# Second attention of an audio tower: q, k and v as products in three parts of rounded operands

**Profiler page.** One profiled execution on the slowest core, in us unless ns is written; L12 is line 12 of the kernel. 1 busy time (PEld: TensorE's weight loads), 2 busy tenths in 40 slices (PEclk: granted clock), 3 DMA queues, 4 the chain that ended last, 5 costly groups with the idle time before them and its releaser, 6 DMA issues. The chain is left out here.

```text
span 1191.2 us, 22447 instructions
## 1 busy us (share of the span) xinstructions
PE 1071.0 (90%) x9410; PEld 868.4 (73%) x9410; DVE 814.1 (68%) x1570; ACT 472.9 (40%) x750; POOL 198.6 (17%) x171
## 2 busy tenths in 40 slices
PE   6799989989899999999999998789979889559997
PEld 4688866767555669788796977667747667459997
DVE  6877768868667755338465569989867777447674
ACT  3565553565322224123040241111137655236664
POOL 1101112300511100000000022344430102311111
PEclk9899999989999999999999999999988898679999
DMA  8860004000000000000000001000030000429992
GB/s 291 253 203 2 2 19 201 1 1 1 1 1 1 1 1 1 2 1 2 1 2 1 1 2 45 1 1 1 1 142 2 1 2 14 152 81 343 347 347 108
DMA packets 29077, 76.81 MB, mean 64 GB/s; under 512 B 5411, under 2 KB 22116, under 8 KB 23346
## 3 DMA queue, kind: packets, MB, share of 16 engines
q1 hardware_dynamic: 26274, 72.32, 16.8%
q0 software_dynamic: 2704, 3.06, 0.8%
HBM read 57.93 MB, written 18.40 MB: 64 GB/s over the span
## 5 line engine op out<-in xcount | busy, mean ns | idle before, releaser
L747 POOL TENSOR_TENSOR var_eps<-moments,c_eps 92x4 f32<-92x4 f32 x31 | 8.0, 257 | 618.7 <-DVE mean L1895 618.6
L1373 PE MATMUL ps<-work,w2a 128*128 128x368 f32 x256 | 80.3, 473 | 3.6 <-issue 3.6
L1373 PEld LDWEIGHTS ps<-work,w2a 128*128 128x128 f32 x256 | 48.3, 190 | 33.6 <-issue 4.2
L1904 DVE TENSOR_TENSOR h<-h,ps 92x1024 f32<-92x1024 f32 x20 | 24.3, 1215 | 52.5 <-PE ps L1385 24.2
L1562 ACT ACTIVATE work<-work 92x736 f32<-92x736 f32 x64 | 52.4, 819 | 18.6 <-DVE work L2056 18.4
L1002 PE MATMUL ps<-ident,work 92*92 92x92 f32 x512 | 52.5, 259 | 7.6 <-ACT work L1562 5.6
L1591 ACT COPY work<-ps 92x736 f32<-92x736 f32 x64 | 46.8, 770 | 31.2 <-PE ps L1002 30.8
L1413 PE MATMUL ps<-wf,work 128*92 128x256 f32 x192 | 48.3, 394 | 10.9 <-DVE h L2458 10.1
L1002 PEld LDWEIGHTS ps<-ident,work 92*92 92x92 f32 x512 | 45.7, 133 | 16.5 <-issue 7.7
L1214 PE MATMUL ps<-xT,wf 128*128 128x368 f32 x144 | 51.0, 496 | 0.0
L1413 PEld LDWEIGHTS ps<-wf,work 128*92 128x92 f32 x192 | 29.3, 163 | 26.7 <-issue 17.9
(11 more groups left out here) (344 smaller groups left out, 2776.2 us busy)
## 6 DMA issues: line engine op xcount, KB each, us to landing
w2a<-in_W SPq DMA_DIRECT2D x18, 1024.0 KB, 7.5
sorted_x<-zrow SPq DMA_DIRECT2D x108, 130.0 KB, 3.0
w<-in_W SPq DMA_DIRECT2D x10, 1024.0 KB, 6.1
wf<-in_W SPq DMA_DIRECT2D x10, 1024.0 KB, 8.0
w2a<-in_w2a SPq DMA_DIRECT2D x1, 4096.0 KB, 12.1
w2a<-in_w SPq DMA_DIRECT2D x2, 1280.0 KB, 5.3
work<-sorted_x SPq DMA_DIRECT2D x19, 130.0 KB, 4.9
wf<-in_wf SPq DMA_DIRECT2D x1, 2316.5 KB
```

Of the source, the lines that this page charges most:

```text
L1373: last = pe.matmul(pb[:, m, 0:CH], wt[:, j, m * P:(m + 1) * P], a2_uv[:, b, j, :], start=(b == 0 and j == 0), stop=(b == 1 and j == 7))
```

**Old kernel.**

| | before |
|---|---|
| median of three runs | 1192.7 us |
| profiled execution, its own time | 1192.98 us |
| its span in the trace | 1191.2 us |
| TensorE busy | 1071.0 us (90%) |
| VectorE busy | 814.1 us (68%) |
| ScalarE busy | 472.9 us (40%) |
| GpSimd busy | 198.6 us (17%) |

**Computes.**

```python
h = h + _L1_attn_ref(_layernorm(h), Wqkv, bqkv, Wln, bln)

def _L1_attn_ref(x, Wqkv, bqkv, Wln, bln):
    qkv = x @ Wqkv + bqkv                       # (1472 rows x 256) @ (256 x 768)
    q, k, v = jnp.split(qkv, 3, axis=2)
    q = q - q.mean(axis=2, keepdims=True)
    k = k - k.mean(axis=2, keepdims=True)
    q2, k2 = q * q, k * k
    q2 = _l2norm(q2 / (q2.sum(axis=2, keepdims=True) + 1e-7), axis=-1)
    k2 = _l2norm(k2 / (k2.sum(axis=2, keepdims=True) + 1e-7), axis=-2)
    kv = jnp.einsum('bnc,bnd->bcd', k2, v)
    t2 = jnp.einsum('bnc,bcd->bnd', q2, kv) / math.sqrt(N)
    return (v + t2) @ Wln + bln
```

**Modification.** The products q, k and v of `attn1` are now made in three parts, as those of `attn0`. ScalarE rounds the weights (128 x 1536) into `uT_high` in `ffn0` after the second chunk's `xT`, ahead of the scaling of the next chunk; VectorE makes their rest in place of the weights in the third chunk of `ffn0`, ahead of the square `kk`. ScalarE's copies to `xT` of the four chunks become copies to `xT_high`, and VectorE makes `xT_low` of each (`low_part`), the first within `ffn0`, the others at fixed places of its order in `attn1`. The slot of a turned chunk is now released by VectorE. The product with `w_ln` is as it was.

```diff
-        w_qkv, w_ln = view(w1, 0, KB, 3 * D), view(w1, 1536, KB, D)
+        w_ln = view(w1, 1536, KB, D)
+        qkv_at = [uT_high[:, 0:KB * 3 * D], w1_parts[:, 0:KB * 3 * D]]
+        w_qkv = [t.rearrange("p (k n) -> p k n", k=KB) for t in qkv_at]
...
+        def next_in_parts(u):
+            last = UNROLL - 1
+            return (Where.stage in ("tok", "attn0", "attn2") or Where.stage == "ffn0" and u == last
+                    or Where.stage == "attn1" and u < last)
...  TensorE, attn1
+            pe.wait_ge(qkv_low, 1)
...
-                    done(rows_by_w(pb, xT[:, u % 2], w_qkv[:, :, part * D:(part + 1) * D]), (n, u))
+                    for g in range(G):
+                        last = in_parts(flat(pb, G * D)[0:T, g * D:(g + 1) * D],
+                                        lambda a, kb: (xT_high, xT_low)[a][:, u % 2, kb, g * T:(g + 1) * T],
+                                        lambda b, kb: w_qkv[b][:, kb, part * D:(part + 1) * D])
+                    done(last, (n, u))
...  ScalarE, next_xT
-                if Where.stage in ("tok", "attn0", "attn2"):
+                if next_in_parts(u):
                     sc.copy(xT_high[:, b].bitcast(F32R), pb[:, :, 0:CH]).then_inc(x_high.up(), 1)
                 else:
                     free(sc.copy(xT[:, b], pb[:, :, 0:CH]), ("xT", u))
...  ScalarE, ffn0
                     next_xT(u)
-                    slots.emptied(sc, ("xT", u))
+                    if u == 1:
+                        weights(sc, "attn1")
+                        sc.copy(qkv_at[0].bitcast(F32R), w1[:, 0:KB * 3 * D]).then_inc(qkv_high, 1)
                     if u + 1 < UNROLL:
+                        slots.emptied(sc, ("xT", u))
                         scaled(coming(u)[1])
...  VectorE, ffn0
+            def qkv_parts():
+                v.wait_ge(qkv_high, 1)
+                v.tensor_tensor(qkv_at[1].bitcast(F32R), w1[:, 0:KB * 3 * D], qkv_at[0],
+                                ALU.subtract).then_inc(qkv_low, 1)
...
                     if u > 0:
                         next_norm(u)
+                    if u == 2:
+                        qkv_parts()
                     slots.emptied(v, ("k", u))
                     v.tensor_tensor(kk, f0_relu, f0_relu, ALU.mult).then_inc(k_act.up(), 1)
+                    if u + 1 == UNROLL:
+                        low_part(u)
                     slots.emptied(v, ("xT", u))
...  VectorE, attn1
                 brought(1, 0)
+                low_part(0)
                 statistics_of(1, 0)
...
                 brought(1, 1)
+                low_part(1)
                 statistics_of(1, 1)
...
                     values(u + 2)
+                    if u == 0:
+                        low_part(2)
```

More of the change, by code:

```diff
@@ L505, in tower @@
         w0_low = signal("w0_low", tok=2)
-        x_high = signal("x_high", tok=1, attn0=4, attn2=3)
+        x_high = signal("x_high", tok=1, attn0=4, ffn0=1, attn1=3, attn2=3)
         uv_high, uv_low = sem("uv_high"), sem("uv_low")
+        qkv_high, qkv_low = sem("qkv_high"), sem("qkv_low")
         q_masked = sem("q_masked")
@@ L1932, in low_part @@
                 b = coming(u)[1]
-                v.wait_ge(x_high.sem, x_high.at(1 if Where.stage == "tok" else u + 1))
+                v.wait_ge(x_high.sem, x_high.at(1 if Where.stage in ("tok", "ffn0") else u + 1))
                 pb = slots.filled(v, ("xT", u))
```

**Forecast.** TensorE was taken to bound ffn0; in attn1 VectorE runs without a gap through two chunks and ScalarE sets the middle. Terms +1.1 +1.8 +1.1 -0.8 = +3.2 us gave 1195.9 us, range 1192.3 to 1198.5.

**Effect.** The edit hardly moved the run time (+0.28%).

The changed kernel took 1194.34 us (median of 20 runs, 1191.35 to 1200.39) against 1192.18 us of the kernel before (20 runs, 1188.21 to 1194.75). The ratio is 1.0028 with a 95% interval of 1.0015 to 1.0042: slower by 1.8 to 5.0 us. The ratio is estimated over the runs of both kernels and is not the quotient of the two medians, which lie 2.2 us apart. A second set gave 1194.16 us against 1192.78 us, a ratio of 1.0019 (1.0003 to 1.0035).

A forecast was written before the change was run, and what follows sets the result against it.

The forecast's parts named there:

- ScalarE's copy: In ffn0, copying 1536 weight columns takes 1.5 us and delays the scaling; with 0.4 us of slack, TensorE loses 1.1 us.
- VectorE's subtraction: In ffn0, subtracting the weights right ahead of the square kk takes 1.8 us, and all of it is lost.
- The low parts in attn1: The first puts 0.9 us into VectorE's unbroken run, making ScalarE about 1.1 us later; later ones fall where VectorE waits.
- the shorter products: In attn1, only v of the third chunk lies on the path, so making products in parts gives about 0.8 us back.
- the next four products after the first k and q: In attn1, they feed VectorE, which is slower than TensorE, so shortening them was expected to gain nothing.
- The way to the other side: TensorE paces most of attn1, two thirds of 6.6 us are real, weights cost 2.9 us: 1191.2 us; no separate chance given.
- the 6.6 us of product time taken out: In attn1, twelve products at 2.9 us in parts against about 3.5 us in float32 save TensorE some 6.6 us.

The follow-up runs named there:

- subtraction on GpSimd in ffn0: The changed kernel with VectorE's subtraction of the weights made by GpSimd within ffn0, ScalarE's copy left in place: 1191.35 us against 1192.49 us before, ratio 0.9999.
- all parts on GpSimd, early: The changed kernel with both weight parts made by GpSimd in attn0, behind its addition of the second chunk's bias: 1186.3 us against 1192.78 us before, ratio 0.9955.
- all parts on GpSimd, late: The changed kernel with both weight parts made by GpSimd behind `root(1)` in attn0, not in ffn0: 1198.33 us against 1192.49 us before, ratio 1.0028.

**Why the prediction was right in its total, and where its steps missed.**

**The total.** 1195.9 us was forecast from 1192.7 us, +3.2 us; measured were +1.8 to +5.0 us, with the medians 2.2 us apart. That the sum fell inside is in part luck: ffn0 and attn1 up to VectorE's third sum over the columns lost 4.8 and 4.9 us in two traces of the changed kernel, against the 3.2 us forecast, and the rest of the program varies by more than the difference. The main cause of the slower time is the preparation of the weights in ffn0, on the path that TensorE waits for: the last three chunks of ffn0 took 37.10 and 36.82 us in two traces of the changed kernel against 32.76 us before, and 32.76 us again once GpSimd made the same parts earlier, in attn0, where the kernel took 0.9955 of the time before instead of 1.0019. Of those 7.9 us between the medians, ffn0 explains 4.1 to 4.3; where the others come from no trace shows.

**ScalarE's copy** was put at 1.5 us of work and 1.1 us of loss, from four activations of the same columns together and 0.4 us of slack. It took 1.47 us and cost 1.23 us, near the forecast. The slack is not seen: ScalarE's scaling began 1.23 us later, since it starts just before the copy's end, VectorE's mixing waits for the scaling, and VectorE's next product of r and kv came 1.23 us later too.

**VectorE's subtraction** was put at 1.8 us of work, all of it lost, because the square behind it ended just as TensorE needed it. It took 1.75 us, TensorE waited 1.65 us, and where the clock held, in the kernel before with only the weights' preparation put in, the chunk was 1.41 us longer. The step that missed is that the sum counted the wait and not what the wait does: in both traces of the changed kernel the granted clock then fell from 2.4 to 1.2 GHz (1.00 to 0.50 in the windows) for some 3 us, the kv product took 5.38 and 5.09 us instead of 3.69 us, and the chunk was 3.09 and 2.80 us longer. ffn0 was forecast at +2.9 us and measured at +4.3 and +4.1 us.

That the clock held behind the same wait in one kernel and fell in another agrees with the Trainium skill, "TensorE: Matmul & The Clock Gate", Part 1, which has the clock at one of two levels by TensorE's recent activity and says that the moment of a switch varies between runs of one kernel.

**The low parts in attn1** were put at 1.1 us of loss, and the shorter products at 0.8 us of gain, since VectorE and not TensorE seemed to pace the stage. Read along the changed kernel's own traces, both sizes are near: ScalarE's squares of the first chunk's q come 0.76 us later, VectorE's first column sum 0.77 and 1.24 us later, and from there to the second sum 0.43 and 0.44 us are won back, where v of the third chunk is made. At the third sum the loss is 0.48 and 0.81 us, against +0.3 us forecast.

But the two terms don't stand by themselves. With the low parts made and the products left in float32, attn1 up to its third column sum was 3.3 us longer than before, part of it by TensorE's lower clock; the three-part products took 2.8 and 2.5 us of that away in the two traces of the changed kernel. The step that failed is the reading that the next four products after the first k and q count for nothing because VectorE is the slower one. VectorE's order has the low part behind the k and q of the chunk before, so TensorE stands 3.24 us for it (2.23 us with float32 products) and only then makes the next k and q, with the turning over of the third chunk behind them. With float32 products that turning over came 4.2 us later than before, and ScalarE's work and the first column sum 2.6 us later; with the shorter ones it came 1.2 and 2.8 us later. So the low parts cost little only because the products are short, and the sum had no such term.

**The later stages** weren't in the sum, as the change doesn't touch them. But they vary by more than the change is worth. The same 6591 matmuls from attn1's end to the end of the span took 882.49 us before, 882.60 and 879.90 us in the changed kernel's traces, and 875.32 us with the weights' preparation alone.

**The way to the other side** was that TensorE paces attn1, so that two thirds of the 6.6 us of product time taken out are real and the time ends at 1191.2 us. The 6.6 us are themselves low: the 3.5 and 2.9 us that they rest on give 7.2 us for twelve products, and the traces 3.46 and 2.85 us, or 7.3 us. Beside the low parts 2.5 to 2.8 us of it were real, and they did no more than make up for the low parts: up to the third column sum attn1 was 0.5 us longer than before also in the one trace of the kernel without any weights' preparation in ffn0. That this kernel is faster in the total, ratio 0.9955, is therefore not shown to be the products' doing.

**What to carry to other kernels.**

A one-time preparation is cheap only where nothing that another engine is about to wait for stands behind it in its engine's order, or is stalled beside it on another engine: 3.2 us of ScalarE and VectorE work in ffn0 cost over 4 us; 5 us of GpSimd work beside a VectorE product that others awaited delayed the next stage by 5.4 us; and the same work 30 us earlier, where the stalled product had slack behind it, delayed nothing. Where a sum has a new wait of TensorE in it, add as a second case what the matmuls behind it take at half clock, here 1.4 to 1.7 us, about as much as the wait itself. Before two terms are added up, ask whether one sets what the other is worth, as the short products did for the low parts. Where the unchanged rest of a program varies by some 10 us from trace to trace, judge a change of 3 us by many runs and by the length of its own stages between common events, not by the ends of two traces.

**What the runs showed of the hardware.**

VectorE stalls beside GpSimd. With both inputs in SBUF, one VectorE product took 3.69 us instead of 0.92 us while GpSimd subtracted two SBUF operands for 3.43 us, and four mixing instructions took 4.03 us instead of 2.07 us. The first stall began 0.52 us after GpSimd's subtraction had. The Trainium skill says in "SBUF — State Buffer", section "Who interferes with whom", that a VectorE instruction with two SBUF inputs contends with a GpSimd instruction that reads SBUF, and that the one issued first holds the port for its whole length; these traces agree, 3.69 us being about the 2.91 us that were left of GpSimd's 3.43 us and the product's own time. Start times alone don't tell who is held up, though. In ffn0 of the changed kernel GpSimd's power of 92 x 4 began 0.76 us before VectorE's subtraction of the weights; yet the subtraction took 1.75 us and the power 4.20 us, where it takes 2.53 us in the other chunks:

```profile
198.63 4.20 POOL L757 TENSOR_TENSOR rstd<-var_eps,c_neg_half 92x4 f32<-92x4 f32 x1
```

The same instructions gave different stage lengths, and the shorter ones have the higher granted clock. The table gives the rest of the program, one trace to a row, from the first gate matmul, with the same 6591 matmuls in each trace:

| kernel | rest, us | mean granted clock there |
|---|---|---|
| subtraction on GpSimd in ffn0 | 873.69 | 0.97 |
| weights' preparation alone | 875.32 | 0.96 |
| low parts, products in float32 | 876.03 | 0.96 |
| changed, second trace | 879.90 | 0.95 |
| before | 882.49 | 0.95 |
| changed, first trace | 882.60 | 0.95 |
| all parts on GpSimd, early | 882.76 | 0.95 |
| all parts on GpSimd, late | 884.12 | 0.95 |

So up to 10 us can come and go far behind a change, in stages that it leaves as they are. Whether a shift of a stage's start brings this on, or only chance from execution to execution, isn't shown: single runs of one kernel, the one with the weights' preparation alone, spread from 1185.71 to 1200.21 us. Why the clock falls at some waits and not at others wasn't settled.
